# Adding the rows of h1 to the output rows by transposes of h1T instead of an identity product

### What does this kernel compute?

```python
h = jnp.maximum(_layernorm(x, axis=-1), 0.0)
x = x + _L1_gnn_ref(h, edge_index, edge_attr_128, mw1, mb1, uw1, ub1, uw2, ub2)

# in _L1_gnn_ref, with N = 625 segments wherever indices meet them
messages = jax.nn.silu(concatenate([nodes[src], edge_features], axis=1) @ mw1 + mb1)
aggregated = jax.ops.segment_sum(messages, dst, num_segments=nodes.shape[0])
upd_in = jnp.concatenate([nodes, aggregated], axis=1)
updated = jax.nn.silu(upd_in @ uw1 + ub1) @ uw2 + ub2
return nodes + updated
```

### What does the change do?

The seven 128-column pieces of PSUM buffer 2 take h1 from its transposed copy in SBUF: each piece of h1T is the stationary operand, the identity is the moving one, and the transposed result is added to the open group. The two calls with the identity as stationary operand and h1 as moving operand go. The bias ahead of them, the wait for silu and the product with UW2 behind them stay as they were.

```diff
                     bias(pe, PS[2], 2)
-                    for lo, hi in HALVES:
-                        pe.matmul(PS[2][:, lo:hi], ID[:], flat(H1[(s - 6) % 2])[:, lo:hi], start=False, stop=False,
-                                  skip_group_check=True)
+                    for u in range(G):
+                        pe.matmul(PS[2][:, u * P:(u + 1) * P], HT[n % 2][:, u, :], ID[:], is_transpose=True,
+                                  start=False, stop=False, skip_group_check=True)
                     pe.wait_ge(silu_done, t.at(lambda q: number(q) + 1, 6))
```

### Where does the old version spend its time?

One profiled execution on the slowest core, in us unless ns is written; L12 is line 12 of the kernel. 1 busy time (PEld: TensorE's weight loads), 2 busy tenths in 40 slices (PEclk: granted clock), 3 DMA queues, 4 the chain that ended last, 5 costly groups with the idle time before them and its releaser, 6 DMA issues. The chain is left out here.

```text
span 1380.1 us, 19385 instructions
## 1 busy us (share of the span) xinstructions
PE 941.0 (68%) x4673; PEld 640.6 (46%) x4673; DVE 1165.7 (84%) x3820; ACT 878.5 (64%) x1976; POOL 973.0 (71%) x928
## 2 busy tenths in 40 slices
PE   1235345544538888888788883558887876899990
PEld 1223233323326665565555652335564543477770
DVE  5868897898899979999999989999999999644540
ACT  1576677676676767786777866777877777422110
POOL 7888888888855876888878855468888722007775
PEclk9557766767679999999999996567999987899996
DMA  4533433433362223334223332244555420456740
GB/s 128 83 89 111 147 98 103 150 117 101 113 199 97 74 74 107 114 120 146 95 97 103 125 94 80 98 148 154 182 182 166 153 94 28 163 175 216 260 157 33
DMA packets 72496, 171.58 MB, mean 124 GB/s; under 512 B 19635, under 2 KB 26315, under 8 KB 72418
## 3 DMA queue, kind: packets, MB, share of 16 engines
q1 hardware_dynamic: 53602, 151.21, 33.8%
q0 software_dynamic: 18816, 19.51, 5.5%
HBM read 105.95 MB, written 71.03 MB: 128 GB/s over the span
## 5 line engine op out<-in xcount | busy, mean ns | idle before, releaser
L932 ACT ACTIVATE work<-x_in,minus_mean_rstd,rstd 128x128 f32<-128x128 f32 x588 | 235.1, 481 | 218.6 <-DVE minus_mean_rstd L1217 218.5
L846 POOL DMA_INDIRECT x_in<-in_x,gather_index x196 | 217.4, 1109 | 63.9 <-issue 63.6
L1131 PE MATMUL ps<-h1T,UW 128*128 128x512 f32 x224 | 146.3, 794 | 131.9 <-DVE h1T L1304 131.9
L1011 ACT ACTIVATE h<-x,minus_mean_rstd,rstd 128x128 f32<-128x128 f32 x588 | 234.6, 483 | 0.0
L959 ACT ACTIVATE work<-work,minus_mean_rstd,rstd 128x128 f32<-128x128 f32 x588 | 234.3, 481 | 0.0
L1231 DVE BATCH_NORM_STATS2 stats<-x_in 128x6 f32<-128x128 f32 x588 | 164.4, 282 | 54.5 <-DMA x_in<-in_x,gather_index 54.5
L832 POOL TENSOR_TENSOR x_beta<-x_in,beta_row 128x896 f32<-128x896 f32 x84 | 175.3, 2089 | 3.3 <-DVE x L1274 2.2
L1099 PE MATMUL ps<-ident,h 128*128 128x128 f32 x392 | 64.7, 315 | 149.3 <-ACT h L1011 149.0
L1259 DVE BATCH_NORM_STATS2 stats<-work 128x6 f32<-128x128 f32 x588 | 158.3, 282 | 0.0
L869 POOL DMA_INDIRECT slot_of_node_scratch<-map_value,map_index x98 | 128.6, 1312 | 27.8 <-issue 27.8
L835 POOL TENSOR_TENSOR work<-work,gamma_row 128x896 f32<-128x896 f32 x35 | 73.7, 2106 | 104.0 <-ACT work L959 104.0
(11 more groups left out here) (115 smaller groups left out, 2148.3 us busy)
## 6 DMA issues: line engine op xcount, KB each, us to landing
x_in<-in_x SPq DMA_DIRECT2D x56, 448.0 KB, 3.9
out<-y SPq DMA_DIRECT2D x56, 448.0 KB, 4.4
key_row<-in_keys SPq DMA_DIRECT2D x28, 448.0 KB, 5.9
e_in<-in_e SPq DMA_DIRECT2D x14, 448.0 KB, 5.3
v_scratch<-v SPq DMA_DIRECT2D x14, 448.0 KB, 6.2
edge_part_scratch<-hidden SPq DMA_DIRECT2D x14, 448.0 KB, 6.2
h_src_scratch<-h SPq DMA_DIRECT2D x14, 448.0 KB, 7.0
v_window<-v_scratch SPq DMA_DIRECT2D x14, 448.0 KB, 4.9
```

What stands on the lines that cost most here:

```text
L846: pool.indirect_dma_start(out=X[(s + 3) % 4][:, u, :], out_offset=None, in_=x, in_offset=bass.IndirectOffsetOnAxis(ap=IX[n % 2][:, u:u + 1 ...
L932: ins = act.activation(W[s % 4][:, u, :], X[s % 4][:, u, :], ACT.Relu, bias=nb[:, 0, u:u + 1], scale=rs[:, 0, u:u + 1])
L1011: ins = act.activation(H1[q % 2][:, u, :], Z[q % 4][:, u, :], ACT.Relu, bias=nb[:, 2, u:u + 1], scale=rs[:, 2, u:u + 1])
L1131: ins = pe.matmul(PS[0][:, lo:hi], UW[:, 0, :], flat(HT[number(s - 5) % 2])[:, lo:hi], start=True, stop=True)
```

### What were the times without the change?

| | before |
|---|---|
| median of the runs | 1373.66 us |
| span of the profiled execution | 1380.1 us |
| TensorE matmul busy | 941.0 us (68%) |
| TensorE weight load busy | 640.6 us (46%) |
| VectorE busy | 1165.7 us (84%) |
| ScalarE busy | 878.5 us (64%) |
| GpSimd busy | 973.0 us (71%) |
| the identity product, L1086 | 116.6 us busy in 224 instructions |
| the transposes of h1, L1099 | 64.7 us busy in 392 instructions |

### What did the forecast say?

Over most of the span VectorE or what feeds it was taken to bound the kernel. Gains of 2 to 3 us mid-span and 2 us in the tail summed to 4.5 of 1373.7 us: 1369 us predicted, range 1360 to 1377 us.

### Did it help?

Run time went up by 0.63%.

The changed kernel takes 1384.08 us, the median of 5 runs (1380.87 to 1387.04), against 1373.66 us before (1369.39 to 1378.54, 5 runs): a ratio of 1.0063, 95% interval 1.0042 to 1.0085. Run once more on another chip, the same kernel gave 1.0066 (1.0043 to 1.009). It is slower by about 0.6%, some 9 us.

A forecast was written before the change was run, and what follows sets the result against it.

The forecast's parts named there:

- Seven transposes take 0.98 us in place of 1.77 us, about 0.9 us a group in the mean: TensorE, 56 dense groups: transposes replace the identity product, 0.98 for 1.77 us at full clock, mean 1.16 against 2.08 us.
- TensorE is rid of some 50 of its 941 us: Over the 56 dense groups TensorE's busy time falls by some 50 of 941 us, nearly all of it slack.
- No new wait comes with it: At the transposes: h1T was already read one tick earlier and is not overwritten before the next transposes are done.
- VectorE's waits for the second product, 31.5 us, shrink by some 10 us at most: Before VectorE adds x1: 13 waits, 31.5 us, each shrink by 0.8 to 1 us, 10 to 13 us at most.
- 2 to 3 us of that reach the end in the middle, and 2 us in the tail: Mid-span, other VectorE waits take up over half, leaving 2 to 3 us; last three or four groups give 2 us.
- The strongest way to the other side: the clock falls, the products with UW2 are late for VectorE, 1384 us: Less matmul work halves TensorE's clock over more ticks; UW2 products and update sums come late; about 1384 us; slower by over 0.5%: 0.10.

### Why was the prediction wrong?

**The main cause.** The freed time of TensorE was of no use, and VectorE and GpSimd came to block each other for longer. In the stage in which the messages are computed (14 of the kernel's ticks, one new group of rows each), VectorE is busy for 98 to 99% of the time, and GpSimd, with its gathers and two elementwise operations, waits for another engine or a DMA for only some 3 us of it. VectorE's small operations stand still while GpSimd's two elementwise operations run, 4.7 to 4.9 us for an operation of 0.16 us, and some of GpSimd's gathers last 1.7 us or more instead of 1.0 us (8 of 91 before, 15 after, the longest 2.5 us). How much is lost a tick depends on where in VectorE's tick GpSimd's operations fall. With the transposes the stage fell into the worse pattern in both profiles that there are: it took 195.6 and 194.3 us against 189.4 us before, while the rest of the span was 1.1 and 5.9 us shorter. In the first of them the settled pattern costs 0.2 us a tick, and two ticks in which GpSimd came latest took 14.7 and 14.8 us in place of 13.0 us. With those two operations of GpSimd cut to 1 of 128 columns, the kernel took 1190.15 us without the change and 1190.66 us with it: no loss shows, where 0.63% would have been 7.5 us, though four runs each leave room for some 0.4%. And with idle products of about 1 us a group given back to TensorE (54.9 and 60.0 us over 56 groups) the changed kernel came to ratios of 1.0019 and 1.0011, whether they stood ahead of y (the output rows) or behind it. That these two engines block each other is shown; that the change acts through it alone is argued, as TensorE's granted clock came back together with the products, from 0.817 to 0.846 and 0.845.

The Trainium skill, page SBUF — State Buffer, section Who interferes with whom, says that a VectorE instruction with two SBUF inputs contends with a GpSimd instruction that reads SBUF, and that the order of issue decides who waits. The trace agrees with the first: the operations caught at 4.68 and 4.86 us, L1204 and L1214, have two inputs in SBUF, and both GpSimd operations read it. On the order of issue the records do not bear it out: the two VectorE operations start 0.5 and 0.7 us before the first of GpSimd's two and are the ones that wait, though the times recorded for GpSimd are rough.

Point by point:

- *Seven transposes take 0.98 us in place of 1.77 us, about 0.9 us a group in the mean.* Right: 68.2 us in place of 116.6 us over 56 groups.
- *TensorE is rid of some 50 of its 941 us.* Half right: 29.0 us. The product behind the transposes took 13.6 us more (over 1.8 us in 17 of the 56 groups against 11 before, where 1.72 us is its time at full clock) and the one with h1T 4.5 us more, as more of them ran at a lower granted clock.
- *No new wait comes with it.* It held for the semaphores of the changed lines and missed for the kernel: VectorE waited three times, 3.7 us in all, for an earlier y to be stored.
- *VectorE's waits for the second product, 31.5 us, shrink by some 10 us at most.* The size was right, 21.2 us were left.
- *2 to 3 us of that reach the end in the middle, and 2 us in the tail.* This is the step that failed: a gain of 4.5 us in the sum, where some 9 us were lost. It took VectorE's busy time as fixed and asked only which of its waits would shrink. Its busy time rose by 8.9 us with the same 3820 instructions. Ahead of the message stage its waits for the second product fell by 4.8 us, but its busy time rose by 5.8 us, and the stage began at 919.1 in place of 918.6 us. In the stage, where only 3.0 us of waits for TensorE had stood, 4.2 us more of busy time and 3.7 us of waits for stores came, and it took 6.2 us more. Behind it 1.6 us were gained in this profile and 0.2 us in the second of the changed kernel, against the 2 us of the forecast; by its own terms, 0.8 us for each of three or four groups, that would have been 2.4 to 3.2 us. In the tail the 0.8 us was won just before the last y, and 1.5 us went to the half clock ahead of it.
- *The strongest way to the other side: the clock falls, the products with UW2 are late for VectorE, 1384 us.* The time was met and the clock did fall, but VectorE's waits for that product shrank instead of growing, so it was not this way. That the clock takes part in choosing the pattern is not excluded: the message stage had a granted clock of 0.90 to 0.93 in the three profiles where it was short and 0.87 to 0.89 in the five where it was long.

What stays open: what sets the pattern with which the stage is entered, and how often. With the transposes in the message ticks alone the ratio was 1.0039, with them everywhere else 1.0008, so most of the loss seems to come from within the stage; yet the intervals overlap, and the one profiled execution of the latter had the long stage too. Whether the lower clock is a cause or a consequence of the long stage no run tells: the two ran together. There is only one profiled execution of each kernel and two of the changed one, and that of the kernel before, 1380.1 us, lay 6 us above its median, so the profiles place 5 to 6 us of the loss, and the remaining few us are placed nowhere.

### What carries over to other kernels?

When two engines that both run near their limit can block each other, the busy time of neither is a constant. Look for a short operation whose record is many times its usual length, and for what the other engine did in that stretch, before putting a freed microsecond of a third engine into the sum; here that third engine was slack, and freeing 29.0 us of its time was followed by a loss of some 9 us. Two lines of work that GpSimd did "for free" cost VectorE 208.6 us of its 1165.7 us here, so how they are placed, or who does them, is worth a trial of its own; none of these runs moved them.

### What was not expected of the hardware?

- A VectorE operation of 128x21 numbers, 0.16 us alone, is recorded as 4.68 or 4.86 us when two GpSimd operations of 2.1 us follow each other, and as 2.6 or 2.8 us when there is one. It counts as busy, so a VectorE at 98% in the profile was held up for a good part of it.
- Such a coupled pair settles into a repeating pattern, with two successive ticks of 27.2 us or of 27.6 us, and stays in it for most of the 14 ticks in some executions (from the second tick on with the idle products added) and for the last seven in that of the kernel before.
- Transposes added to the changed kernel raised the mean granted clock from 0.817 to 0.840, near the 0.846 that added products of about the same length gave. The Trainium skill, page TensorE: Matmul & The Clock Gate, Part 4, says that the full clock does not engage for transposes; as means over a span these numbers do not bear that out. In the message stage alone the clock was 0.87 with added transposes and 0.93 with added products, one profile each, but there it went with the length of the stage in every profile (0.87 to 0.89 in the long ones, one of them without a transpose into that PSUM group), so it says nothing of transposes as such.
